# Row padding of the DRAM tensors of an attention and mixture-of-experts layer on eight cores

## The edit

Every row of `xT`, `xo` (the residual), `wqkv`, `wo`, `w1x` and `w2x` gets 256 more f32 values (1 KB) at its end, which no transfer reads; every row of `wpre` gets 256 bf16 values (512 bytes), which none writes or reads. All transfers keep their sizes, shapes, queues and order; the distance between rows changes:

| tensor | row before | row after |
|---|---|---|
| xT | 32 KB | 33 KB |
| xo | 64 KB | 65 KB |
| wqkv | 48 KB | 49 KB |
| wo | 128 KB | 129 KB |
| w1x, w2x | 88 KB | 89 KB |
| wpre | 4 KB | 4.5 KB |

```diff
+PAD = 256
-    xT = nc.dram_tensor("xT", [4 * 128, 16 * 512], F32, kind="ExternalInput").ap()
-    xo = nc.dram_tensor("xo", [128, NT * D], F32, kind="ExternalInput").ap()
-    wqkv = nc.dram_tensor("wqkv", [8 * 128, 3 * 4096], F32, kind="ExternalInput").ap()
-    wo = nc.dram_tensor("wo", [128, 16 * D], F32, kind="ExternalInput").ap()
-    w1x = nc.dram_tensor("w1x", [NE * 128, FCH * D], F32, kind="ExternalInput").ap()
-    w2x = nc.dram_tensor("w2x", [NE * 128, FCH * D], F32, kind="ExternalInput").ap()
+    xT = nc.dram_tensor("xT", [4 * 128, 16 * 512 + PAD], F32, kind="ExternalInput").ap()
+    xo = nc.dram_tensor("xo", [128, NT * D + PAD], F32, kind="ExternalInput").ap()
+    wqkv = nc.dram_tensor("wqkv", [8 * 128, 3 * 4096 + PAD], F32, kind="ExternalInput").ap()
+    wo = nc.dram_tensor("wo", [128, 16 * D + PAD], F32, kind="ExternalInput").ap()
+    w1x = nc.dram_tensor("w1x", [NE * 128, FCH * D + PAD], F32, kind="ExternalInput").ap()
+    w2x = nc.dram_tensor("w2x", [NE * 128, FCH * D + PAD], F32, kind="ExternalInput").ap()
...
-    wpre = nc.dram_tensor("wpre", [len(PRE_UNITS) * 128, D], BF16).ap()
+    wpre = nc.dram_tensor("wpre", [len(PRE_UNITS) * 128, D + PAD], BF16).ap()
...
-                    out=wpre[k * 128:(k + 1) * 128, :],
+                    out=wpre[k * 128:(k + 1) * 128, 0:D],
...
-                return sb.dma("sync", lambda e: e.dma_start(out=dst, in_=wpre[k * 128:(k + 1) * 128, :]))
+                return sb.dma("sync", lambda e: e.dma_start(out=dst, in_=wpre[k * 128:(k + 1) * 128, 0:D]))
```

More of the change, by code:

```diff
@@ L755, in load_unit @@
             if kind == "w2d":
-                halves = w2x[ge * 128:(ge + 1) * 128, :].rearrange("p (h c) -> p h c", h=2)
+                halves = w2x[ge * 128:(ge + 1) * 128, 0:FCH * D].rearrange("p (h c) -> p h c", h=2)
                 return sb.dma("gpsimd", lambda e: e.dma_start(
@@ L1409, in _host_inputs, with padded @@
     ebias = np.asarray(inputs["L0_ffn_bias"], dtype=f32)
+    def padded(a):
+        return np.ascontiguousarray(np.pad(a, ((0, 0), (0, PAD))))
     def qk_lay(W):
@@ L1453, in _host_inputs @@
         masks.append(np.ascontiguousarray(m))
+    wqkv, wo_l, w1x, w2x = [padded(a) for a in (wqkv, wo_l, w1x, w2x)]
     in_maps = []
@@ L1463, in _host_inputs @@
         in_maps.append({
-            "xT": xT_l, "xo": xo_r, "wqkv": wqkv, "wo": wo_l,
+            "xT": padded(xT_l), "xo": padded(xo_r), "wqkv": wqkv, "wo": wo_l,
             "w1x": w1x, "w2x": w2x, "b1x": b1x, "b2x": b2x,
```

## What the kernel has to compute

```python
q, k, v = x @ Wq, x @ Wk, x @ Wv
u = layernorm(x + softmax(mask(q @ k.T) / sqrt(128)) @ v @ Wo)
h = relu(u @ shared_w1 + shared_b1)
out = u + sum(h @ shared_w2) + shared_b2.sum()
vals, idx = top_k(sigmoid(u @ centroids.T) + bias, 4)     # gating = vals / sum
out += sum_e gating[e] * (relu(u @ w1[e] + b1[e]) @ w2[e] + b2[e])
y = layernorm(u + out)
```

## The kernel as it stood

| | before |
|---|---|
| time, median of 3 runs | 2606.37 us (2602.66 to 2686.8) |
| profiled execution, its own time | 2613.81 us |
| its span (slowest core, core 4) | 2612.6 us |
| spans of the 8 cores | 2572.6 to 2612.6 us |
| PE busy | 2157.2 us (83%) |
| DVE / ACT / POOL busy | 33% / 21% / 14% |
| DMA moved | 454.47 MB, mean 174 GB/s |
| HBM read / written | 659.38 MB / 150.99 MB, 310 GB/s over the span |
| software queue (casts, indirect) | 80208 packets, 300.15 MB, 76.6% of the 16 DMA engines' span |
| hardware queue | 40752 packets, 151.47 MB, 18.6% |
| chain of waits | PE 46%, DMA 39%, ACT 6%, issue 5%, DVE 3% |

### Profiler output for the unedited kernel

How to read it: one execution, slowest core, us unless ns; L and a number is a source line. 1 busy time by engine, 2 the same in 40 slices (tenths; PEclk the granted TensorE clock), 3 DMA queues, 4 the chain that set the end, 5 groups by cost and what they waited for, 6 DMA issues and landing times.

```text
span 2612.6 us, 36079 instructions; the slowest of 8 cores (2572.6 to 2612.6 us)
## 1 busy us (share of the span) xinstructions
PE 2157.2 (83%) x13096; PEld 1205.7 (46%) x13327; DVE 851.1 (33%) x1448; ACT 558.0 (21%) x834; POOL 378.1 (14%) x583
## 2 busy tenths in 40 slices
PE   5899999999998589875676988798868888789695
PEld 3555656646656244332433545345545444344231
DVE  0244444444444334571120101013101022436346
ACT  0033333434334422201000111011111111010015
POOL 1010111010110000111121222122222102102110
PEclk9999999999999589997788998999889998899897
DMA  9599999999996999999999999999999978999995
GB/s 157 81 117 120 120 117 117 118 121 117 121 118 111 156 159 140 165 111 161 146 203 218 232 188 262 197 249 192 270 195 257 187 224 177 210 284 214 195 222 209
DMA packets 121165, 454.47 MB, mean 174 GB/s; under 512 B 16872, under 2 KB 17384, under 8 KB 115328
## 3 DMA queue, kind: packets, MB, share of 16 engines
q0 software_dynamic: 80208, 300.15, 76.6%
q1 hardware_dynamic: 40752, 151.47, 18.6%
HBM read 659.38 MB, written 150.99 MB: 310 GB/s over the span
## 4 chain that ended last, share of the span: by engine, by line
PE 46%; DMA 39%; ACT 6%; issue 5%; DVE 3%; POOL 1%; DVEq 0%; ACTq 0%; SPq 0%; POOLq 0%
DMA ar<-w2x 13%; DMA ar<-w1x 8%; PE PP L346 7%; PE PP L1253 7%; PE PP L365 6%; PE PP L1217 6%; DMA wpre<-w1x 5%; DMA wpre<-w2x 4%; ACT ar L502 4%; PE PP L330 4%; DMA ar<-y_scr 3%; PE PP L491 3%; PE PP L516 3%; PE PP L671 3%; PE PP L455 2%
## 5 line engine op out<-in xcount | busy, mean ns | idle before, releaser
L1217 PE MATMUL PP<-ar 128*128 128x256 bf16 (+1 forms) x2816 | 383.0, 296 | 70.2 <-DMA ar<-w1x 52.9
L1253 PE MATMUL PP<-ar 128*128 128x512 bf16 x1359 | 370.4, 407 | 47.3 <-DMA ar<-w2x 34.4
L1217 PEld LDWEIGHTS PP<-ar 128*128 128x128 bf16 x2816 | 282.8, 102 | 179.0 <-issue 92.5
L849 PE MATMUL PP<-ar 128*128 128x512 bf16 x664 | 195.6, 407 | 68.2 <-DMA ar<-w2x 28.2
L502 ACT COPY ar<-PP 128x1024 bf16<-128x1024 bf16 (+1 forms) x192 | 153.3, 799 | 441.1 <-PE PP L491 441.1
L1253 PEld LDWEIGHTS PP<-ar 128*128 128x128 bf16 x1408 | 132.6, 102 | 245.2 <-issue 128.7
L365 PE MATMUL PP<-ar 128*128 128x256 bf16 x2048 | 241.5, 273 | 0.0
L865 DVE SCALAR_TENSOR_TENSOR ar<-PP,ar 128x512 f32<-128x512 f32 x256 | 169.7, 689 | 213.2 <-PE PP L849 196.9
L346 PE MATMUL PP<-ar 128*128 128x512 bf16 x992 | 235.4, 379 | 3.3 <-DMA ar<-wqkv 1.8
L1133 DVE COPY ar<-PP 128x960 bf16<-128x960 bf16 x96 | 55.8, 599 | 536.4 <-PE PP L1124 536.3
L461 DVE TENSOR_REDUCE st_sb<-PP 128x1 f32<-128x256 f32 (+7 forms) x128 | 173.8, 1357 | 138.1 <-PE PP L455 119.7
(11 more groups left out here) (129 smaller groups left out, 1789.5 us busy)
## 6 DMA issues: line engine op xcount, KB each, us to landing
ar<-wpre SPq DMA_DIRECT2D x184, 512.0 KB, 10.9
ar<-w1x POOLq DMA_DIRECT2D x106, 512.0 KB, 13.8
ar<-w2x POOLq DMA_DIRECT2D x106, 512.0 KB, 23.2
wpre<-w1x POOLq DMA_DIRECT2D x92, 512.0 KB, 24.9
wpre<-w2x POOLq DMA_DIRECT2D x92, 512.0 KB, 24.7
ar<-y_scr SPq DMA_DIRECT2D x64, 512.0 KB, 9.9
ar<-wqkv POOLq DMA_DIRECT2D x24, 1024.0 KB, 25.2
ar<-xT POOLq DMA_DIRECT2D x8, 1024.0 KB, 38.1
```

The source lines that it names most:

```text
L849: m = sb.mm((lambda e, j=j, w=w, bank=bank, ti=ti, dn=dn, last=last: e.matmul(psum_bank(bank), Hs[j][:, ti * 128:(ti + 1) * 128], w[:, dn ...
L1217: m = sb.either("tensor", j, *[[(lambda e, dc=dc, w=w, bank=bank, cols=cols: e.matmul(psum_bank(bank)[:, 0:cols], w[:, dc * 128:(dc + 1) * ...
L1253: m = sb.mm((lambda e, fc=fc, w=w, po=po, t=t, dn=dn, end=end: e.matmul(psum_bank(2 * t + dn), Hr(fc)[:, t * 128:(t + 1) * 128], w[:, po * ...
```

## On the chip

The kernel needs nearly the same time, 0.37% more.

| | before | after |
|---|---|---|
| time, median | 2610.18 us (42 runs) | 2620.59 us (42 runs) |
| ratio after to before | | 1.0037, 95% interval 1.0025 to 1.005 |
| profiled execution, its own time | 2613.81 us | 2617.39 us |
| its span, core 4 the slowest in both | 2612.6 us | 2616.3 us |
| mean of the 8 cores' spans | 2590.2 us | 2596.2 us |

The kernel is slower by 0.37%, about 10 us. The ratio leaves disturbed runs out, the medians do not. Bytes, packets and instructions are the same to the last one.

What follows compares the result with a forecast made beforehand. DMA was taken to bound the start and the experts, TensorE attention. With no bytes, packets, waits or instructions removed, the sum had no term of certain size: 2600 us, 2550 to 2645 us in 8 of 10 cases.

Steps and rivals of the forecast that it cites:

- DMA sets the pace among the experts, TensorE in attention: Whole kernel: TensorE busy 281 of 300 us in attention; DMA paces the very start and the experts, with 145 us waits.
- Two stages with different row distances at one rate look like a common ceiling of bytes: Attention and experts: 354 and about 350 GB/s estimated, read as a limit of bytes rather than conflicts of addresses.
- no term of certain size: Sum for the whole kernel: no sure gain or loss, likeliest a few us either way, 2600 us.
- The ceiling is at about 350 GB/s in both stages: Attention: 236 read plus 118 written, 354 GB/s; experts: 229 GB/s delivered, over half by casts, again about 350 GB/s.
- TensorE's waits for weights and x are 145 us: Experts: waits for w1x, w2x and xT of 52.9 + 34.4 + 28.2 + 29.8 us, all that faster transfers return at once.
- 3% of transfer speed is worth 31 us at most by the chain: Whole kernel: 3% quicker or slower transfers move the chain's 1019 us DMA by 31 us at most, TensorE's waits 10 to 20.
- The strongest way to the slower side: Attention: 8 KB pieces straddling boundaries make casts fall behind, only about 19 of 300 us slack; 2670 us; over 2% slower: 0.13.
- The other extreme: Padding stops DMA engines meeting in one memory part, casts 8 to 10% faster, half of 145 us gone; 2530 us; over 2% faster: 0.17.

## Afterwards

### Why the prediction was wrong

The forecast was 2600 us, about 6 us quicker than the 2606.37 us then known of the kernel before, with 2550 to 2645 us as the range; measured were 2620.59 us against 2610.18 us, slower by 0.37% (interval 0.25 to 0.5%).

The cause, shown: the early units in `wpre`, cast to bf16 ahead of their use and read back among the experts, had touching rows of 4 KB and now have rows of 4.5 KB, and are read more slowly. With `wpre` alone padded the kernel lost 0.31% (0.11 to 0.51%); with all six inputs padded and `wpre` left alone it lost nothing that can be seen (0.9999, 0.9978 to 1.002). A 4 KB packet of those reads took 210.5 ns before, 215.2 ns after and 216.2 ns with `wpre` alone padded, but 210.8 ns when `wpre` took the same room with touching rows. At 8 KB rows it took 237.0 ns and the kernel lost 1.21% (0.77 to 1.64%). The mean of the eight cores' spans, over many runs, says the same with less scatter: 7.0 us longer for the change, 7.8 us (5.1 to 10.5 us) with `wpre` alone padded, 1.6 us (-1.5 to 4.6 us) with the inputs alone and 36 us at 8 KB.

Point by point:

- *DMA sets the pace among the experts, TensorE in attention.* Right in the main. With `wpre` rows of 4.5 KB the mean core had lost 0.6 us up to 1176 us, and 6 us at the end. But the early casts do not end with attention: about 50 of the 184 are issued after 960 us, and the chain of waits runs through nine of them for 223 us, from 1065 to 1291 us.
- *Two stages with different row distances at one rate look like a common ceiling of bytes, so distances do nothing.* This is the step that failed. The ceiling is there: in a run of the transfers without the layer, every kind came to 319 to 329 GB/s a core (40 casts to SBUF: 41.9 MB read in 127.6 us; 32 pairs: 50.3 MB in 153.3 us; 64 early units: 33.6 MB in 105.2 us). But two stages with different mixtures can only be compared to some per cent, and a row distance moves the rate by about 1% at most values and by 5% at 8 KB. The conclusion "no term of certain size" left the sum without the one term there was, the reads of `wpre`. The 6 us by which the forecast lay below the known time had no term behind them either; their side was a guess.
- *The ceiling is at about 350 GB/s in both stages.* Too high in both. In attention all 118 GB/s were counted as casts from DRAM to DRAM. The issues from 320 to 620 us are 50 such casts of 1.57 MB read and written, and 8 wqkv loads that read 2.1 MB and write no DRAM: about 95 MB in 300 us, 318 GB/s. Among the experts casts were said to be more than half of what is delivered. From 1600 to 2000 us they were 68 units, 35.7 of some 92 MB; 229 GB/s and the 89 GB/s that these casts read besides make 318 again. The issues before, in that stretch:

```profile
ar<-wpre SPq DMA_DIRECT2D x69, 512.0 KB, 10.4
ar<-w1x POOLq DMA_DIRECT2D x35, 512.0 KB, 13.9
ar<-w2x POOLq DMA_DIRECT2D x33, 512.0 KB, 22.9
```

- *TensorE's waits for weights and x are 145 us, all that faster transfers could give back at once.* These were the four largest lines of that kind, on one core. With the smaller ones (among them w1x 16.4 and w2x 11.8 us at two other lines, 14.3 us for `wpre`) and the 38.4 us for gathered tokens, core 4 waited 236 us for transfers, and the mean core 209 us.
- *3% of transfer speed is worth 31 us at most by the chain, and 10 to 20 us by TensorE's waits.* Rows of 8 KB for `wpre` made a cast to SBUF paired with the read of an early unit 2.9% longer in a run of the transfers alone, and the kernel 32 us longer by the ratio. TensorE's waits for transfers, mean of 8 cores, grew by 23 us (209.4 to 232.5 us), a little more than was said, and TensorE was busy 11 us longer, at a mean granted clock of 0.924 against 0.929, a term that the sum did not have. (For the change itself the waits grew by 4.4 us, no more than the scatter of one trace: 2.8 us with the inputs padded alone.) That the chain's DMA share gives almost the same (39% of 2612.6 us, times 2.9%, is 30 us) is in part luck: in it 223 us are the casts to `wpre` behind attention, of a kind whose packets slowed by 1.9% in attention, and the 31 us said to be the most were passed by the 36 us that the mean core's span lost.
- *The strongest way to the slower side: pieces of 8 KB at odd starts make the casts fall behind in attention, 2670 us.* The side was right, the place wrong. Casts to SBUF took 127.6 us with rows of 88 KB and 127.8 us at 89 KB; casts from DRAM to DRAM were no slower (195.6 and 194.5 us).
- *The other extreme, padding frees the casts from meeting in one part of the memory, 2530 us.* Casts from DRAM to DRAM, alone, got 0.6% quicker with the new rows, and 0.7% with w1 left at 88 KB (156.7 and 155.6 us for 32), so it comes with the rows that they write and not with those of the inputs. In the kernel it is not seen: a 4 KB packet of their queue took 577.7 ns in attention before and 581.6 ns after.

The missing term can be sized afterwards. In the stages of 32 such pairs, 4.5 KB against 4 KB rows, an early unit cost 1.2/32 us more in one measurement and 0.7/32 us in the other; times 184 units that is 4 to 7 us. The kernel lost 10 us by the ratio (8 us with `wpre` alone padded) and 7 to 8 us by the mean core's span. For 8 KB rows the same sum gives 25 us against 32 and 36 us. Mechanism and order of size agree; what the sum leaves out at 8 KB goes with two things seen there, the casts to `wpre` that slowed by 1.9% (of their 223 us on the chain that is 4 us, an estimate) and the longer busy time of TensorE. Which of them caused how much of the rest was not separated.

What stays open: which property of the addresses makes 8 KB bad and 6 and 12 KB good, and why the granted clock fell with it. The place of the tensors in memory does not matter that can be seen: with `wpre` given the same room but touching rows, the mean core's span was 0.7 us shorter (interval -3.6 to 2.2 us). Rows of 6 or 12 KB were not tried in the kernel; by the pairs (152.9 and 152.5 against 153.6 us) they would give 4 to 6 us, an estimate.

### What to carry to other kernels

A tensor that the kernel itself writes and reads back deserves a layout decision of its own, apart from the inputs': here 184 reads of it set a loss of 0.37%, while padding all inputs, most of the bytes read, changed nothing that could be seen. Padding is not harmless by itself: rows of 4 KB that touched were better than rows of 4.5 or 8 KB. "Both stages run at the same GB/s" shows a ceiling, not that the ceiling is indifferent to layout; compare one kind of transfer at two layouts, alone, with a mark between stages, which resolves a per cent in one run where whole kernels need dozens. And when the loss is small, sum TensorE's waits for transfers over all lines and all cores: the four largest lines of one core fell by 3 us while the mean core lost 6, and it takes the mean span of many runs to tell 7 us from the scatter of one trace.

### What the runs showed of the hardware that I had not expected

- The distance between 4 KB rows matters in no simple order: 64 loads of 512 KB took 103.8 us at 6 KB, 105.2 at 4 KB, 106.2 at 4.5 KB and 110.8 at 8 KB, with 103.9 at 12 KB and 104.9 at 128 KB without gaps.
- Pieces of 8 KB, one out of each long row, show nothing of it between the two distances tried: with rows of 88 or 89 KB the casts to SBUF took 127.6 and 127.8 us.
- Slower reads of one queue did not slow the other's packets: at 8 KB rows the hardware queue's packets went from 210.5 to 237.0 ns, the software queue's in the same stretch from 381.8 to 374.4 ns.
- Slower transfers went with a lower granted clock of TensorE: the mean over the runs was 0.929 before, 0.928 with padded `wpre` rows and 0.924 with rows of 8 KB, where TensorE was busy 11 us longer with the same instructions.
